# Stacked transfers of queries and keys in four steps of two, and a new set of ranks for every step of the order

**Trace summary.** The page is one execution under the profiler, slowest core; times in us unless marked ns, Lnnn a source line. Parts: engine busy times, 40 slices in busy tenths (PEclk is TensorE's granted clock), DMA queues, the critical chain, the costliest instruction groups (busy, mean ns, idle before and its releaser), DMA issues.

```text
span 602.0 us, 13523 instructions
## 1 busy us (share of the span) xinstructions
PE 581.7 (97%) x4720; PEld 386.5 (64%) x4720; DVE 473.5 (79%) x1797; ACT 404.9 (67%) x690; POOL 316.5 (53%) x382
## 2 busy tenths in 40 slices
PE   8999999799999999999999999999999999999995
PEld 4586554355456666766766676666666666767884
DVE  2857799668878889988998898889888898863555
ACT  3654566356757677777687767776778686776663
POOL 8140343223514585376654865475358465657873
PEclk9999999669979999999999999999999999999998
DMA  8801005202502004250001602500017000000000
GB/s 300 275 3 36 1 3 166 47 3 107 108 3 106 3 7 102 100 114 3 14 9 41 175 19 105 109 20 2 2 47 185 4 2 19 3 2 20 1 19 19
DMA packets 25269, 34.67 MB, mean 58 GB/s; under 512 B 7849, under 2 KB 14450, under 8 KB 24946
## 3 DMA queue, kind: packets, MB, share of 16 engines
q1 hardware_dynamic: 24450, 33.80, 19.7%
q10 hardware_dynamic: 752, 0.01, 0.1%
HBM read 20.17 MB, written 13.11 MB: 55 GB/s over the span
## 4 chain that ended last, share of the span: by engine, by line
PE 62%; DVE 11%; SPq 6%; DMA 5%; issue 3%; POOL 2%; ACT 2%; DVEq 0%; POOLq 0%
PE turn L1514 15%; PE turn L1505 14%; PE psV L1570 11%; PE psW L1558 7%; PE psS L1540 5%; SPq L1254 5%; DVE psS L1791 4%; DMA qT<-shiftT 3%; PE turn L1471 2%; DMA qT<-stackq 1%; PE turn L1484 1%; PE turn L1450 1%; SPq L1272 1%; PE turn L1437 1%; PE turn L1384 1%
## 5 line engine op out<-in xcount | busy, mean ns | idle before, releaser
L1791 DVE CUSTOM_DVE_ANT_0 psS<-psS,maskb 128x128 f32<-128x128 f32 (+1 forms) x498 | 232.3, 517 | 50.1 <-PE psS L1540 48.8
L1698 ACT ACTIVATE prob<-psW 128x1024 f32<-128x1024 f32 (+1 forms) x192 | 183.2, 954 | 75.3 <-PE psW L1558 74.6
L1342 POOL TENSOR_SCALAR_AFFINE_SELECT prob<-prob 128x512 f32<-128x512 f32 x128 | 81.5, 647 | 167.1 <-ACT prob L1698 167.1
L1514 PE MATMUL turn<-wexp,late 128*128 128x128 f32 x1016 | 128.2, 280 | 0.2
L1514 PEld LDWEIGHTS turn<-wexp,late 128*128 128x128 f32 x1016 | 118.9, 192 | 10.9 <-issue 5.0
L1856 DVE SCALAR_TENSOR_TENSOR late<-late,turn 128x512 f32<-128x512 f32 x128 | 86.2, 682 | 32.2 <-ACT late L1656 31.5
L1540 PE MATMUL psS<-kT,qT 24*128 24x256 f32 (+1 forms) x498 | 103.2, 408 | 1.6 <-DVE top L1791 0.8
L1558 PE MATMUL psW<-qT,kT 26*128 26x256 f32 (+2 forms) x512 | 94.5, 405 | 4.9 <-DMA qT<-shiftT 3.5
L1570 PE MATMUL psV<-prob,va 128*32 128x512 f32 (+3 forms) x1024 | 90.2, 458 | 0.1
L1656 ACT ACTIVATE late<-turn 128x512 f32<-128x512 f32 x128 | 76.7, 599 | 17.5 <-PE turn L1505 13.4
L1356 POOL TENSOR_TENSOR late<-late 128x512 f32<-128x512 f32 x62 | 79.9, 1288 | 4.9
(11 more groups left out here) (283 smaller groups left out, 750.3 us busy)
## 6 DMA issues: line engine op xcount, KB each, us to landing
kT<-stackk SPq DMA_DIRECT2D x28, 192.0 KB
qT<-stackq SPq DMA_DIRECT2D x28, 192.0 KB
qT<-shiftT SPq DMA_DIRECT2D x256, 2.0 KB
stackk<-ks SPq DMA_DIRECT2D x7, 512.0 KB, 2.7
stackq<-qs SPq DMA_DIRECT2D x7, 512.0 KB, 3.8
prob<-in_xT SPq DMA_DIRECT2D x4, 512.0 KB, 6.3
X<-in_x SPq DMA_DIRECT2D x1, 2048.0 KB, 15.8
out<-late SPq DMA_DIRECT2D x8, 256.0 KB, 2.4
```

Of the source, the lines that this page charges most:

```text
L1342: pool.affine_select(out=blk, in_=blk, compare_op=ALU.is_ge, fill=0.0, base=0, pattern=[[0, 4], [1, P]], channel_multiplier=-1).then_inc(s ...
L1514: last = mm(into[:, D * c:D * c + D], hid[:, n % 2, k, P * c:P * c + P], wexp2[:, n, k, :], start=(k == 0), stop=(k == 1))
L1698: A(into, src, ACT.Exp).then_inc(s["exp_ready"], 1)
L1791: last = V.tensor_tensor_reduce(at, at, maskb[:, T - P * (c + 1):T], 1.0, BIG, ALU.add, ALU.max, top[:, u % 2, c, 2 * p + j:2 * p + j + 1])
```

**Timings so far.**

| | before |
|---|---|
| median of 3 runs | 603.48 us (601.23 to 604.79) |
| the profiled execution | 603.87 us, span 602.0 us |
| PE (TensorE matmul) busy | 581.7 us, 97% |
| DVE (VectorE) busy | 473.5 us, 79% |
| ACT (ScalarE) busy | 404.9 us, 67% |
| POOL (GpSimd) busy | 316.5 us, 53% |
| chain that ended last, by engine | PE 62%; DVE 11%; SPq 6%; DMA 5%; issue 3% |

**Reference program.**

```python
def _mla(h, Wq, Wdkv, Wuk, Wuv, Wo):
    B, S, D = h.shape
    hd = D // HEADS
    q = (h @ Wq).reshape(B, S, HEADS, hd)
    c = h @ Wdkv
    k = (c @ Wuk).reshape(B, S, HEADS, hd)
    v = (c @ Wuv).reshape(B, S, HEADS, hd)
    scores = jnp.einsum('bqhd,bkhd->bhqk', q, k) / jnp.sqrt(jnp.asarray(hd, h.dtype))
    causal = jnp.tril(jnp.ones((S, S), bool))
    scores = jnp.where(causal, scores, jnp.asarray(-1000000000.0, h.dtype))
    a = jax.nn.softmax(scores, axis=-1)
    out = jnp.einsum('bhqk,bkhd->bqhd', a, v).reshape(B, S, D)
    return out @ Wo
...
x = _layernorm(x + _L0_attn_ref(x, ...), axis=-1)
x = _layernorm(x + _L0_ffn_ref(x, ...), axis=-1)   # x + _mla(rmsnorm(x)), then + _moe(rmsnorm(x))
```

**Patch.** Each stack step becomes four with ranks of their own: 0 and 1 load the keys' four row groups two by two, 2 and 3 those of the queries; only the first waits for the store and for the matmuls that read the buffers last. The number of transfers, their sizes and the waits of their readers stay as they were. Beside that, every table of `PLACES` (score, maximum, weight, select, value, gate, hidden, down and all the others) has new ranks in every batch. The core of the diff:

```diff
 PLACES = {
...
     "score": {
-        0: [37, 38, 45, 52, 55, 60, 72, 73, 78, 81, 85, 93, 100, 104, 112, 118, 132, 137, 145, 158, 164, 165,
-            179, 188],
-        1: [192, 205, 208, 214, 221, 225, 232, 238, 243, 250, 260, 271, 280, 289, 295, 304, 309, 316, 323,
-            331, 336, 339, 349, 361],
...
+        0: [46, 50, 52, 54, 56, 57, 61, 69, 75, 78, 94, 97, 102, 106, 117, 125, 130, 137, 144, 160, 166, 175,
+            181, 192],
+        1: [197, 208, 211, 223, 231, 239, 241, 250, 255, 262, 275, 280, 287, 293, 298, 301, 309, 313, 323,
+            331, 337, 341, 350, 354],
...
     "store": {
-        1: [131],
-        2: [247],
-        3: [389],
-        4: [583],
-        5: [866],
-        6: [981],
-        7: [1292],
-    },
-    "stack": {
-        1: [143],
-        2: [300],
-        3: [556],
-        4: [617],
-        5: [895],
-        6: [1051],
-        7: [1307],
+        1: [120],
+        2: [243],
+        3: [444],
+        4: [671],
+        5: [813],
+        6: [1063],
+        7: [1244],
     },
...
     "shift": {
-        0: [66, 94, 144, 193],
-        1: [233, 266, 311, 354],
-        2: [403, 453, 510, 560],
-        3: [609, 652, 713, 757],
-        4: [817, 857, 911, 962],
-        5: [1040, 1073, 1122, 1167],
-        6: [1229, 1265, 1318, 1371],
-        7: [1428, 1464, 1519, 1561],
+        0: [66, 90, 142, 205],
+        1: [229, 284, 324, 357],
+        2: [412, 463, 510, 572],
+        3: [625, 673, 731, 774],
+        4: [832, 872, 932, 988],
+        5: [1036, 1079, 1131, 1185],
+        6: [1237, 1290, 1348, 1388],
+        7: [1451, 1485, 1525, 1578],
     },
...
+    "stack": {
+        1: [123, 133, 163, 168],
+        2: [307, 314, 343, 348],
+        3: [451, 466, 480, 528],
+        4: [672, 683, 693, 722],
+        5: [840, 858, 910, 981],
+        6: [1064, 1087, 1109, 1116],
+        7: [1253, 1256, 1286, 1302],
     },
...
                 elif what == "stack":
 
-                    sp.wait_ge(s["stored"], 16 * STORE_MOVES * b)
-                    wait(sp, "st_ps", WEIGHT_STEPS * NG * (b - 1))
-                    for tile, dram in ((kT, stackk), (qT, stackq)):
-                        rows = dram.rearrange("(g a m) j t -> a (m j) g t", g=NG, a=4)
-                        for a in range(4):
-                            sp.dma_start(tile[R * a:R * a + SHIFT, b % 2, :, :].bitcast(F32), rows[a]
-                                         ).then_inc(s["stacked"], 16)
+                    if n == 0:
+                        sp.wait_ge(s["stored"], 16 * STORE_MOVES * b)
+                        wait(sp, "st_ps", WEIGHT_STEPS * NG * (b - 1))
+                    tile, dram = (kT, stackk) if n < 2 else (qT, stackq)
+                    rows = dram.rearrange("(g a m) j t -> a (m j) g t", g=NG, a=4)
+                    for a in range(2 * (n % 2), 2 * (n % 2) + 2):
+                        sp.dma_start(tile[R * a:R * a + SHIFT, b % 2, :, :].bitcast(F32), rows[a]
+                                     ).then_inc(s["stacked"], 16)
                 elif what == "ship":
```

More of the change, by code:

```diff
@@ L612 @@
 PLACES = {
-    "score": {
[16 rows of a table removed]
-    },
-    "maximum": {
[16 rows of a table removed]
+    "maximum": {
[16 rows of a table added]
+    },
+    "score": {
[16 rows of a table added]
     },
     "weight": {
[16 rows of a table removed]
[16 rows of a table added]
     },
     "select": {
[8 rows of a table removed]
[8 rows of a table added]
     },
     "value": {
[8 rows of a table removed]
[8 rows of a table added]
     },
     "gate": {
[8 rows of a table removed]
[8 rows of a table added]
     },
     "hidden": {
[8 rows of a table removed]
[8 rows of a table added]
+    },
+    "sum": {
[8 rows of a table added]
+    },
+    "down": {
[8 rows of a table added]
     },
     "add": {
[8 rows of a table removed]
-    },
-    "down": {
[8 rows of a table removed]
-    },
-    "sum": {
[8 rows of a table removed]
[8 rows of a table added]
     },
     "unread": {
[3 rows of a table removed]
[3 rows of a table added]
     },
     "values": {
-        0: [32, 47, 53, 54],
-        1: [129, 246, 257, 283],
-        2: [364, 382, 401, 431],
-        3: [620, 657, 676, 749],
-        4: [836, 853, 867, 958],
-        5: [964, 1066, 1082, 1114],
-        6: [1142, 1228, 1280, 1282],
-        7: [1308, 1391, 1426, 1468],
+        0: [30, 37, 42, 64],
+        1: [129, 193, 237, 271],
+        2: [339, 397, 484, 505],
+        3: [520, 626, 663, 735],
+        4: [854, 906, 972, 1004],
+        5: [1054, 1083, 1093, 1213],
+        6: [1250, 1322, 1325, 1334],
+        7: [1344, 1412, 1595, 1620],
@@ L761 @@
+        6: [1237, 1290, 1348, 1388],
+        7: [1451, 1485, 1525, 1578],
     },
     "heads": {
-        0: [149, 199, 229, 281],
-        1: [317, 365, 408, 458],
-        2: [499, 552, 629, 648],
-        3: [708, 754, 809, 862],
-        4: [916, 959, 1019, 1060],
-        5: [1112, 1162, 1225, 1267],
-        6: [1312, 1361, 1418, 1458],
-        7: [1510, 1553, 1595, 1621],
+        0: [148, 198, 257, 278],
+        1: [322, 371, 417, 453],
+        2: [513, 579, 635, 678],
+        3: [716, 780, 828, 877],
@@ L771 @@
+        4: [926, 978, 1034, 1073],
+        5: [1125, 1182, 1231, 1284],
+        6: [1345, 1386, 1442, 1481],
+        7: [1532, 1585, 1610, 1636],
     },
     "turn": {
-        0: [152, 210, 240, 288],
-        1: [328, 371, 440, 461],
-        2: [516, 574, 641, 672],
-        3: [721, 778, 841, 874],
-        4: [927, 999, 1054, 1085],
-        5: [1124, 1179, 1251, 1275],
-        6: [1329, 1387, 1449, 1478],
-        7: [1530, 1575, 1623, 1627],
+        0: [151, 206, 265, 289],
+        1: [328, 375, 446, 465],
@@ L781 @@
+        2: [526, 591, 655, 686],
+        3: [736, 793, 868, 885],
+        4: [937, 1006, 1055, 1097],
+        5: [1154, 1192, 1279, 1297],
+        6: [1353, 1398, 1466, 1505],
+        7: [1549, 1603, 1619, 1649],
+    },
+    "stack": {
[6 more added lines that the diff above has]
+        7: [1253, 1256, 1286, 1302],
     },
     "raw": {
-        1: [101, 116, 133],
@@ L784 @@
-        2: [223, 255, 258],
-        3: [406, 407, 420],
-        4: [605, 621, 626],
-        5: [801, 865, 829],
-        6: [1022, 1023, 1018],
-        7: [1212, 1227, 1237],
+        1: [105, 109, 128],
+        2: [235, 253, 246],
+        3: [400, 426, 430],
+        4: [614, 631, 640],
+        5: [816, 834, 846],
+        6: [1017, 1041, 1037],
+        7: [1223, 1241, 1261],
     },
@@ L792 @@
         0: [0],
-        1: [29],
-        2: [105],
-        3: [181],
-        4: [249],
-        5: [457],
-        6: [531],
-        7: [818],
+        1: [33],
+        2: [110],
+        3: [159],
+        4: [256],
+        5: [474],
+        6: [539],
+        7: [829],
     },
     "deviations": {
-        0: [4],
-        1: [31],
-        2: [113],
-        3: [184],
-        4: [252],
-        5: [463],
-        6: [533],
-        7: [822],
+        0: [2],
+        1: [34],
+        2: [113],
@@ L810 @@
+        3: [190],
+        4: [259],
+        5: [475],
+        6: [545],
+        7: [845],
+    },
+    "variances": {
+        0: [4],
+        1: [35],
+        2: [124],
+        3: [200],
+        4: [266],
+        5: [477],
+        6: [553],
+        7: [856],
+    },
+    "offset": {
+        0: [5],
+        1: [48],
+        2: [178],
+        3: [212],
+        4: [276],
+        5: [499],
+        6: [561],
+        7: [908],
     },
     "first root": {
-        0: [8],
-        1: [23],
@@ L814 @@
-        2: [111],
-        3: [194],
-        4: [263],
-        5: [476],
-        6: [551],
-        7: [854],
-    },
-    "variances": {
-        0: [9],
-        1: [36],
-        2: [120],
-        3: [191],
-        4: [259],
-        5: [486],
-        6: [543],
-        7: [830],
-    },
-    "offset": {
-        0: [10],
-        1: [49],
-        2: [127],
-        3: [201],
-        4: [267],
-        5: [492],
-        6: [568],
-        7: [852],
+        0: [7],
+        1: [26],
@@ L840 @@
+        2: [92],
+        3: [174],
+        4: [254],
+        5: [454],
+        6: [530],
+        7: [891],
     },
     "nextT": {
-        0: [13],
-        1: [95],
-        2: [196],
-        3: [355],
-        4: [587],
-        5: [794],
+        0: [14],
+        1: [96],
+        2: [217],
+        3: [391],
+        4: [577],
+        5: [786],
         6: [989],
-        7: [1200],
+        7: [1207],
     },
     "next": {
-        0: [15],
-        1: [48],
-        2: [166],
-        3: [326],
@@ L856 @@
-        4: [515],
-        5: [725],
-        6: [919],
-        7: [1037],
+        0: [17],
+        1: [77],
+        2: [161],
+        3: [251],
+        4: [392],
+        5: [699],
+        6: [959],
+        7: [1149],
     },
     "normalize": {
-        0: [84],
-        1: [71],
-        2: [148],
-        3: [216],
-        4: [285],
-        5: [490],
-        6: [582],
```

(375 more changed lines are left out.)

**After the run.** The edit cost 0.58% of the run time.

The changed kernel takes 606.62 us, the median of 18 runs (603.29 to 620.22), against 603.01 us of the kernel before in 18 runs of the same sessions (599.19 to 608.35). The ratio is 1.0058, with a 95% interval of 1.0033 to 1.0082: slower by about 0.6%. The ratio leaves out five slow runs of the changed kernel, at a mean clock of 0.951 to 0.963 and 616.22 to 620.22 us. The forecast was 597 us, with a range of 588 to 606, and faster.

What follows compares the result with a forecast made beforehand. The prediction took PE, busy 97% of the span where the change acts, to bound the kernel. Its terms: 603.5 - 2.9 (shift wait) - 5 (clock) + 1.5 (new small waits) = 596, rounded up to 597 us, range 588 to 606.

Steps and rivals of the forecast that it cites:

- PE bounds the kernel, so a new order can only win its idle time and its time at the lower clock: Where the change acts, PE is busy 97% of the span, DVE 79%; only PE's idle and lower-clock time can be won.
- The 2.9 us wait of PE for the shift: At shift 2 of batch 0, queued behind batch 1's stacked transfers: issuing it behind at most half their bytes saves 2.9 us.
- The clock then holds, which gives 5 us: Until about 130.5 us, 18 us of PE work at half rate shrink to 9; 5 us counted, as DVE and ACT share the chain.
- The second low stretch: From 168 us in the trace before: costs about 7 us at half rate; nothing counted, since all other orders are new too.
- 1.5 us for new small waits: An allowance of 1.5 us added to the forecast time for new small waits; no place in the kernel named.
- The strongest way to a slower kernel: A new PE gap before 200 us starts an equally long low stretch, the old one staying: about 611 us; slower 0.19.

**Why the prediction was wrong.**

The main cause: the change put a new order beside the split, and at equal granted clock that order costs more than the split gives. "At equal clock" is the mean over a kernel's runs of the time less 430 us x (1 - mean clock), as the clock differs from run to run. The new order with the stacked transfers still in one block ran 8.6 us slower than the kernel before (four runs); splitting them gave back 3.5 us; the whole change is 5.1 us slower at equal clock, and 3.6 us by the medians of common sessions (606.62 against 603.01 us, ratio 1.0058). Most of the gap hangs on VectorE's load: with its row maxima cut from 232 to 133 us in both kernels ("short maxima", which read only the keys on the diagonal of each block), the gap at equal clock fell from 5.1 to 1.1 us, and the changed order was faster by medians, 586.9 against 590.0 us, in part through its higher clock.

Point by point:

- **PE bounds the kernel, so a new order can only win its idle time and its time at the lower clock.** This was the frame of the forecast, and it saw only one side: idle time can also be added. The changed kernel's PE is busy less, 577.1 us against 581.7, but idle for longer, 25.7 us of its span against 20.3, and the kernel is slower. The Trainium skill, in "Perfetto Trace Analysis", Identifying the Most-Contended Engine, calls matmul busy time a poor measure of how close a kernel is to the chip's limit (roofline), since matmuls are pipelined. Here too it didn't rank the two kernels: the slower one has the lower busy time, which also follows the clock (0.991 in its trace, 0.974 before). More waits appear at the weight loads, which overlap the matmuls. From 120 to 490 us they waited 13.8 us for VectorE's maxima in the kernel before, in 38 places, and 20.5 us in the changed one, in 43 (waits of PEld: total us, times, longest us):

```profile
PEld psS L1540 <- DVE top L1791: 13.8, 38, 0.8
```

```profile
PEld psS L1541 <- DVE top L1792: 20.5, 43, 1.3
```

  These waits show where the new order meets VectorE, but not what it costs. With short maxima they were 5.3 us in the old order and 10.3 in the new one, still 5.0 us apart, while the gap in time was 1.1.

- **The 2.9 us wait of PE for the shift goes.** Right. The shift is the eight transfers of 2 KB that fill two rows of the queries, and PE's weights' matmuls wait for them. PE's waits for shiftT fell from 3.5 to 0.6 us in all. The shift's eight small transfers are issued behind four stacked ones instead of eight. That half of the block is the reason was tested two ways. With the block back together in the new order the waits were 4.0 us and the kernel 3.5 us slower at equal clock. With the old order and the whole block moved behind the shift, the wait only changed its place: batch 1's first scores waited 2.0 us for the block's landing, and the time stayed (602.83 against 601.49 us, ratio 0.9991). The Trainium skill's "DMA: Bandwidth & Descriptors", Two DMAs through the same engine are not ordered, says that within one queue of one DMA engine descriptors start in order. The traces fit that, though they show waits and landings and not the starts: behind the whole block the shift landed 5.25 us after its last issue, and ahead of the block PE waited at most 0.4 us for it, while the block landed 8.55 us after its own last issue.

- **The clock then holds, which gives 5 us.** This step failed, in two ways. The low stretch did not need the wait: with the wait gone and the order otherwise old, the clock still fell to 1.2 GHz at 108 us, after 6 us in which PE was busy 5.40. And its 20 us were those of one execution. With the old order up to the first scores of batch 2 and a wait for the shift of 2.2 us, the stretch lasted some 10 us (mean clock 0.50 from 108 to 114 us, 0.65 from 114 to 120). Twenty-five runs of the kernel before had a mean clock between 0.971 and 0.990, median 0.984, and the traced one had 0.974. The changed kernel's 18 runs have a median of 0.984 too. In its trace the clock stays high through 109 to 130 us and falls from 144, 164 and 468 us instead. So the new order moved the low time and did not, in the median of all runs, shorten it: 0 us where the forecast had 5. Without the five longest runs (616.22 to 620.22 us) its median is 0.987, worth 1.3 us at 430 us per unit of clock (an estimate). The second low stretch of the trace before, priced at "about 7 us" and not counted, lasted 6.8 us from 167.6 us, so at half rate it cost 3.4 us at most.

- **1.5 us for new small waits.** This is the term that was mis-sized. The new order alone costs 8.6 us at equal clock. In the pair of traces PE's idle time grew by 5.4 us although the 2.9 us wait was gone, so 8.3 us came in where the forecast had 1.5. The cost sits neither in one place nor in one stage. With the new order up to the first scores of batch 2 (about 170 us) and the old one behind it, the kernel was 4.0 us slower at equal clock (ratio 1.0083); the other way round, 4.1 us (ratio 1.0091). The stretch from the first maximum of batch 2 to the end took 433.3 us with the new order in it, against 426.9 with the old. With the new order first, 3.2 us of the waits for the shift stood in the old order behind it (0.4 in the kernel before), so a part of that cost falls behind the exchange. In PE's own list the waits for the maxima grew from 0.8 to 2.8 us, those for the exponentials from 0.8 to 2.3 us, and those for the outputs from 0.9 to 1.9 us. That is 4.5 us of many waits, each under a microsecond, and more than the 2.9 us won.

- **The strongest way to a slower kernel is a new gap that opens a second low stretch, at 611 us.** The side was right and the mechanism wrong. The trace has no new long gap with a 20 us low stretch behind it; the three waits above, 0.8 us at the longest, are new cost without one.

What stays open: which of the ranks cost most, since no run exchanged the table of a single kind of step. Nor is it shown what makes up the 1.1 us that remain at equal clock with short maxima. As the old order with short maxima still had its 4.1 us wait for the shift and the new one had not, that remainder hides some 5 us of cost (1.1 + 4.1, an estimate that takes the wait at its full length). The exponentials on ScalarE are a candidate that was not tested.

**What to carry to other kernels.**

Before a low stretch of the clock is put into a sum, look at the mean clock of several runs: a single trace may be the unlucky one, and kernels are better compared at the same clock. Where a change comes with a new order of all steps, that order can be the large term (here 8.6 us, against 3.5 for the split), and its cost is many small waits. Add up the whole idle time of the engine that bounds the kernel, and compare the time of one and the same stretch of work in both kernels. The clock makes the busy time alone a poor guide: it fell by 4.6 us in the slower kernel. Moving the block of large transfers only moved the wait here, while splitting it in the new order won about 3.5 us.

**What the runs showed of the hardware.**

The mean granted clock of one and the same kernel differed from run to run between 0.971 and 0.990 (25 runs), and the time with it by 10.4 us (596.63 to 607.01 us), which is more than the whole effect of the change. A fall to 1.2 GHz came after 6 us with PE busy 5.40 of them, without the wait of 2.9 us that stood beside it in the kernel before. In three traces of the same early order, the low stretch that began at 108 to 110 us lasted 20.5, some 14 and some 10 us. Eight transfers of 192 KB landed 8.55 us after the last was issued.
